# Cross-attention on eight cores: second query stack copied ahead of most keys, key stack in parts, and three score rows moved into round 0

### What is the reference?

```python
q = hidden_state @ Wq + bq
k = encoder_hidden_state @ Wk + bk
v = encoder_hidden_state @ Wv + bv
q = q.reshape(b, l, KVH, GROUPS, HD).transpose(0, 2, 3, 1, 4)
k = k.reshape(b, s, KVH, HD).transpose(0, 2, 1, 3)
v = v.reshape(b, s, KVH, HD).transpose(0, 2, 1, 3)
scores = jnp.einsum('bkgld,bksd->bkgls', q, k) * scale
scores = scores + encoder_attention_mask[:, :, None, :, :]
attn = jax.nn.softmax(scores, axis=-1)
out = jnp.einsum('bkgls,bksd->bkgld', attn, v)
out = out.transpose(0, 3, 1, 2, 4).reshape(b, l, H)
out = out @ Wo + bo
x = out + hidden_state
return (x - mu) * jax.lax.rsqrt(var + EPS) * gamma + beta
```

### What was edited?

- `stack_q(1)`, the copies of the second queries, is issued after the key parts of the groups 0, 1 and 5 instead of after all eight. The other high key parts follow it, and then the other low ones. High and low parts have semaphores of their own, in five sets; the third q weights' split on ScalarE waits for the high parts alone.
- The first maxima are transposed into `sc_q[1]` instead of `misc`, the low part of them is made within the last v tile, and the third q projection no longer waits for them; the second row of round 1 does.
- The mask check's product moves eight products ahead of where it was.
- Two rows instead of five stand between the halves of the third q projection; round 0 takes 19 rows instead of 16, two more at its first step and one more at its fifth.

```diff
--- before.py
+++ after.py
@@ -48,12 +48,12 @@
 Q_AT = (6, 7, 0, 1)
 Q_OUT_AT, WQ_HI_AT, WQ_LO_AT = 1, 7, 2
 
-ROWS_AT = [(1, 3, 2, 2, 1, 2, 2, 3)] * 5 + [(1, 3, 2, 2, 1, 3, 2, 2), (1, 2, 2, 2, 2, 0, 0, 0), (0,) * 8]
-LEAD = 7
+ROWS_AT = [(3, 3, 2, 2, 2, 2, 2, 3)] + [(1, 3, 2, 2, 1, 2, 2, 3)] * 4 + [(1, 3, 2, 2, 1, 3, 2, 2), (1, 2, 2, 2, 2, 0, 0, 0), (0,) * 8]
+LEADS = [4] + [7] * (NX - 1)
 Q_FIRST = 3
 
 V_ROWS = ((0, 0, 0), (0, 0, 0), (1, 1, 1), (1, 1, 1), (1, 1, 1), (1, 1, 1), (1, 1, 1), (1, 1, 1))
-Q2_ROWS = (3, 2)
+Q2_ROWS = (1, 1)
 EARLY_ROWS = 12
 K_FIRST = 4
 
@@ -90,7 +90,7 @@
 
 def ahead(x, s):
 
-    at = [LEAD + sum(ROWS_AT[x][:s]) + r for r in range(ROWS_AT[x][s])]
+    at = [LEADS[x] + sum(ROWS_AT[x][:s]) + r for r in range(ROWS_AT[x][s])]
     return [(x + 1 + a // ROWS, a % ROWS) for a in at if x + 1 + a // ROWS < NX]
 
 
@@ -204,7 +204,7 @@
         wq_hi_done, wq_lo_done, wv_hi_done, wv_lo_done = sem("wq_hi_done"), sem("wq_lo_done"), sem("wv_hi_done"), sem("wv_lo_done")
         q_projected, k_projected, v_projected = sem("q_projected"), sem("k_projected"), sem("v_projected")
         q_out1, q_out2, k_out1, k_out2, v_added = sem("q_out1"), sem("q_out2"), sem("k_out1"), sem("k_out2"), sem("v_added")
-        k_loaded = sems("k_loaded", 4)
+        k_hi_loaded, k_lo_loaded = sems("k_hi_loaded", 5), sems("k_lo_loaded", 5)
         bks_set, consts_set, ones_set = sem("bks_set"), sem("consts_set"), sem("ones_set")
         mask_summed, mask_met, flag_step = sem("mask_summed"), sem("mask_met"), sem("flag_step")
 
@@ -224,8 +224,8 @@
 
         LAST = NX - 1
         ALL_ROWS = NX * ROWS
-        K_SETS = ((0, 1), (1, 4), (4, 6), (6, 8))
-        K_SET_OF = [i for i, (a, b) in enumerate(K_SETS) for _ in range(a, b)]
+        K_LO_SETS = ((0,), (1, 5), (2, 6), (3, 7), (4,))
+        K_LO_SET_OF = {g: i for i, groups in enumerate(K_LO_SETS) for g in groups}
 
         sum_parts = lambda x: (ST - 1,) if ADDS[x] > CHAINS[x] else (ST - 1, *range(CHAINS[x] + 1, ST - 2), CHAINS[x])
         wq_slot = lambda m: (m - 1) % 2 if m > 0 else 0
@@ -240,10 +240,6 @@
 
             at, start = ST * x + s, ST * (LAST - 1) + WIDE_AT
             return at == start if first else at >= start
-
-        def max_bank(x):
-
-            return misc if x == 0 else sc_q[1]
 
         def scaled(x):
 
@@ -284,13 +280,20 @@
             sp.wait_ge(kv_lo_done, 3 * (CT - 2))
             sp.dma_start(wv_raw[:], wv).then_inc(wv_in, 16)
 
-            def stack_k(i):
-
-                first, end = K_SETS[i]
-                for g in range(first, end):
+            def stack_k_hi(i):
+
+                halves = len(K_LO_SETS[i])
+                for half in range(halves):
+                    g = i + 4 * half
                     at = g * D % P
-                    for row, part in enumerate((k_out_hi, k_out_lo, k_out_hi)):
-                        sp.dma_start(f32(k_stack[row * D:(row + 1) * D, g]), f32(part[at:at + D, g * D // P])).then_inc(k_loaded[i], 16)
+                    for row in (0, 2):
+                        sp.dma_start(f32(k_stack[row * D:(row + 1) * D, g]), f32(k_out_hi[at:at + D, g * D // P])).then_inc(k_hi_loaded[i], 16)
+
+            def stack_k_lo(i):
+
+                for g in K_LO_SETS[i]:
+                    at = g * D % P
+                    sp.dma_start(f32(k_stack[D:2 * D, g]), f32(k_out_lo[at:at + D, g * D // P])).then_inc(k_lo_loaded[i], 16)
 
             def stack_q(m):
 
@@ -320,15 +323,19 @@
             stack_q(0)
             sp.wait_ge(x_lo_done, X_PIECES)
             sp.wait_ge(k_out2, 2)
-            stack_k(0)
+            stack_k_hi(0)
+            stack_k_lo(0)
             load_wq(2)
-            stack_k(1)
-            load_mask(3)
             sp.wait_ge(wv_lo_done, 1)
             sp.wait_ge(k_out2, 4)
-            stack_k(2)
-            stack_k(3)
+            stack_k_hi(1)
+            stack_k_lo(1)
+            load_mask(3)
             stack_q(1)
+            for i in range(2, 5):
+                stack_k_hi(i)
+            for i in range(2, 5):
+                stack_k_lo(i)
             load_wq(3)
             store_max(0)
             for x in range(NX):
@@ -362,9 +369,7 @@
                 size = len(terms) // QUARTERS
                 if part == 0:
                     pe.wait_ge(wq_lo_done, m + 1)
-                    if m == 2:
-                        pe.wait_ge(max_ready, 1)
-                    elif m > 2:
+                    if m > 2:
                         pe.wait_ge(q_out2, m)
                         wait(pe, o_lo_done, m - 3)
                 if m == 0:
@@ -400,11 +405,12 @@
                 t, h = divmod(r, HEADS)
                 if r == 0:
                     pe.wait_ge(q_loaded[x % 3], ring(x, 3, 192))
-                    first, end = K_SETS[K_SET_OF[x]]
-                    pe.wait_ge(k_loaded[K_SET_OF[x]], 48 * (end - first))
+                    i = K_LO_SET_OF[x]
+                    pe.wait_ge(k_lo_loaded[i], 16 * len(K_LO_SETS[i]))
+                    pe.wait_ge(k_hi_loaded[i], 32 * len(K_LO_SETS[i]))
                     if x == 0:
                         pe.wait_ge(k_out2, 4)
-                elif r == 1 and x > 1:
+                elif r == 1 and x > 0:
                     pe.wait_ge(max_ready, x)
                 wait(pe, q_maxed, ROWS * x + r - 1)
                 for f in range(2):
@@ -416,7 +422,7 @@
 
                 pe.wait_ge(q_maxed, ROWS * (x + 1))
                 start = x % 2 * ROWS
-                nc.tensor.transpose(max_bank(x)[0:MAX_WIDE, 0:P], row_max[:, start:start + MAX_WIDE], ident[:]).then_inc(max_turned, 1)
+                nc.tensor.transpose(sc_q[1][0:MAX_WIDE, 0:P], row_max[:, start:start + MAX_WIDE], ident[:]).then_inc(max_turned, 1)
 
             def score_rows(*place):
                 for x, r in first_rows(*place):
@@ -438,14 +444,15 @@
                         last.then_inc(v_projected, 1)
                     if n % CT == CT - 1:
                         score_rows("v", t, n // CT)
+                    if t == ST - 1 and n == CT - 1:
+                        pe.wait_ge(v_added, 6)
+                        pe.wait_ge(ones_set, 1)
+                        pe.wait_ge(mask_summed, NC * TT)
+                        nc.tensor.matmul(out_ps[0:D, 0:TT * NC], ones[:], mask_abs[:], start=True, stop=True).then_inc(mask_met, 1)
                     if t == ST - 1 and n == 2 * CT - 1:
-                        pe.wait_ge(v_added, 6)
                         pe.wait_ge(consts_set, 2)
                         pe.wait_ge(consts_in, 48)
                         turn_max(0)
-                        pe.wait_ge(ones_set, 1)
-                        pe.wait_ge(mask_summed, NC * TT)
-                        nc.tensor.matmul(out_ps[0:D, 0:TT * NC], ones[:], mask_abs[:], start=True, stop=True).then_inc(mask_met, 1)
             for part in range(len(Q2_ROWS)):
                 q_terms(2, part)
                 score_rows("q", 2, part)
@@ -589,8 +596,8 @@
                 if m == 1:
                     act.wait_ge(q_projected, 1)
                 elif m == 2:
-                    for i, (first, end) in enumerate(K_SETS):
-                        act.wait_ge(k_loaded[i], 48 * (end - first))
+                    for i, loaded in enumerate(k_hi_loaded):
+                        act.wait_ge(loaded, 32 * len(K_LO_SETS[i]))
                 else:
                     wait(act, q_projected, m - 1)
                 nc.scalar.activation(wq_hi[wq_slot(m)][:], wq_raw[:], ACT.Copy).then_inc(wq_hi_done, 1)
@@ -648,7 +655,7 @@
                 act.wait_ge(max_turned, x + 1)
                 if x > 1:
                     act.wait_ge(nm_loaded[(x - 2) % 3], ring(x - 2, 3, 32))
-                nc.scalar.activation(neg_max_t[max_rows(x), 0], max_bank(x)[max_rows(x), 0:P], ACT.Copy, scale=-1.0).then_inc(max_high, 1)
+                nc.scalar.activation(neg_max_t[max_rows(x), 0], sc_q[1][max_rows(x), 0:P], ACT.Copy, scale=-1.0).then_inc(max_high, 1)
 
             def load_mask(n):
 
@@ -810,8 +817,8 @@
                     dve.wait_ge(consts_set, 1)
                 early = x == 0 and r < EARLY_ROWS
                 if (x, r) == (0, EARLY_ROWS + 1):
-                    for i in range(2):
-                        dve.wait_ge(k_loaded[i], 48 * (K_SETS[i][1] - K_SETS[i][0]))
+                    for i in range(4):
+                        dve.wait_ge(k_lo_loaded[i], 16 * len(K_LO_SETS[i]))
                 if x >= 2 and r == 0:
                     dve.wait_ge(max_turned, x - 1)
                 wait_before(dve, q_scored, ROWS * x + r + 1, seen)
@@ -822,7 +829,7 @@
             def low_max(x):
 
                 dve.wait_ge(max_high, x + 1)
-                nc.vector.scalar_tensor_tensor(neg_max_t[max_rows(x), 1], max_bank(x)[max_rows(x), 0:P], -1.0,
+                nc.vector.scalar_tensor_tensor(neg_max_t[max_rows(x), 1], sc_q[1][max_rows(x), 0:P], -1.0,
```

(9 more changed lines are left out.)

### Where does the old version spend its time?

The page is one execution under the profiler, slowest core; times in us unless marked ns, Lnnn a source line. Parts: engine busy times, 40 slices in busy tenths (PEclk is TensorE's granted clock), DMA queues, the critical chain, the costliest instruction groups (busy, mean ns, idle before and its releaser), DMA issues.

```text
span 386.4 us, 5135 instructions; the slowest of 8 cores (380.3 to 386.4 us)
## 1 busy us (share of the span) xinstructions
PE 360.9 (93%) x1826; PEld 221.5 (57%) x1826; DVE 297.0 (77%) x432; ACT 196.4 (51%) x356; POOL 224.2 (58%) x93
## 2 busy tenths in 40 slices
PE   2999999878989999999999999999899999999992
PEld 2868999655546546544654653654444343478881
DVE  2685589754867996998899799797797547994974
ACT  4666421103665665666666556556575796521000
POOL 0000700000599799799799979979968949960000
PEclk9999999869999999999999999999899999999997
DMA  6999698400130040032013003002495230000121
GB/s 191 281 296 313 191 233 199 117 3 2 35 104 0 4 134 2 3 75 64 1 37 102 0 6 79 2 2 68 113 293 209 71 150 0 2 0 2 55 109 54
DMA packets 16173, 34.78 MB, mean 90 GB/s; under 512 B 3472, under 2 KB 5008, under 8 KB 15888
## 3 DMA queue, kind: packets, MB, share of 16 engines
q1 hardware_dynamic: 16144, 34.42, 30.5%
HBM read 22.75 MB, written 2.10 MB: 64 GB/s over the span
## 4 chain that ended last, share of the span: by engine, by line
PE 58%; SPq 15%; DVE 15%; issue 6%; DMA 4%; ACT 1%; DVEq 0%
PE sc_k L464 12%; PE sc_q L411 12%; PE out_misc L475 11%; PE out_misc L374 8%; SPq L303 8%; DVE junk L818 5%; SPq L293 4%; PE sc_q L555 3%; DMA x_raw<-xT 3%; PE out_misc L555 3%; PE sc_k L555 3%; PE sc_q L389 2%; DMA q_stack<-q_out_lo 2%; DVE wo_hi L868 1%; PE out_misc L488 1%
## 5 line engine op out<-in xcount | busy, mean ns | idle before, releaser
L742 POOL TENSOR_TENSOR probs<-probs 128x1024 f32<-128x1024 f32 x84 | 204.8, 2458 | 79.5 <-PE out_misc L475 63.1
L818 DVE CUSTOM_DVE_ANT_0 junk<-sc_q,mask_q 128x1024 bf16<-128x1024 f32 x122 | 145.3, 1219 | 40.8 <-PE sc_q L411 38.0
L669 ACT ACTIVATE probs<-sc_k 128x512 f32<-128x512 f32 x236 | 128.4, 597 | 85.9 <-PE sc_k L464 85.5
L411 PE MATMUL sc_q<-k_stack,q_stack 96*128 96x512 f32 x256 | 79.7, 413 | 6.7 <-DMA q_stack<-q_out_lo 2.9
L464 PE MATMUL sc_k<-q_stack,k_stack 98*128 98x512 f32 x236 | 84.7, 435 | 1.0 <-ACT probs L669 1.0
L464 PEld LDWEIGHTS sc_k<-q_stack,k_stack 98*128 98x128 f32 x236 | 40.1, 190 | 61.7 <-ACT probs L669 54.9
L475 PE MATMUL out_misc<-probs,v_sb 128*32 128x512 f32 x512 | 68.8, 609 | 0.1
L411 PEld LDWEIGHTS sc_q<-k_stack,q_stack 96*128 96x128 f32 x256 | 47.3, 196 | 22.9 <-DVE row_max L818 7.3
L735 POOL MEMSET k_stack<- 2x8192 f32 x1 | 6.9, 6933 | 40.4 <-DVE wv_lo L796 40.4
L859 DVE TENSOR_TENSOR probs<-probs 128x1024 f32<-128x1024 f32 x14 | 25.0, 1822 | 5.0 <-PE out_misc L475 5.0
L475 PEld LDWEIGHTS out_misc<-probs,v_sb 128*32 128x32 f32 x512 | 10.1, 108 | 20.2 <-issue 19.7
(11 more groups left out here) (113 smaller groups left out, 469.8 us busy)
## 6 DMA issues: line engine op xcount, KB each, us to landing
ctx_raw<-ctxT SPq DMA_DIRECT2D x16, 256.0 KB, 9.0
wq_raw<-wq SPq DMA_DIRECT2D x8, 512.0 KB, 3.7
q_stack<-q_out_hi SPq DMA_DIRECT2D x64, 64.0 KB, 2.0
wo_raw<-wo SPq DMA_DIRECT2D x8, 512.0 KB, 9.5
x_raw<-xT SPq DMA_DIRECT2D x4, 512.0 KB, 10.0
mask_q<-mask SPq DMA_DIRECT2D x4, 512.0 KB, 12.1
q_stack<-q_out_lo SPq DMA_DIRECT2D x32, 64.0 KB, 2.0
k_stack<-k_out_hi SPq DMA_DIRECT2D x16, 128.0 KB, 3.4
```

The costliest lines, as they stand in the source:

```text
L411: last = nc.tensor.matmul(sc_q[r % 2][:, f * CH:(f + 1) * CH], q_stack[x % 3][0:R3, h, t * P:(t + 1) * P], k_stack[0:R3, x, f * CH:(f + 1) ...
L669: nc.scalar.activation(probs[:, s, h], k_bank(x, s, h), ACT.Exp).then_inc(exp_done, 1)
L742: nc.gpsimd.tensor_tensor(flat(to)[:, cols], flat(tile)[:, cols], flat(to)[:, cols], ALU.add).then_inc(key_added, 1)
L818: nc.vector.tensor_tensor_reduce(out=(early_junk if early and r % 2 else junk[r % 2])[:], in0=sc_q[r % 2][:], in1=mask_q[:, t], scale=1.0, ...
```

### How long did it take before?

| what | value |
|---|---|
| time, median of 3 runs | 387.27 us (386.67 to 389.91) |
| the profiled execution's own time | 388.15 us |
| its span, slowest core (core 6) | 386.4 us (all cores 380.3 to 386.4) |
| granted TensorE clock by core | 0.977 (core 6) to 0.997 (core 2) |
| busy share of TensorE, VectorE, ScalarE, GpSimd | 93%, 77%, 51%, 58% |
| chain that ended last | TensorE 58%, SyncE's queue 15%, VectorE 15%, issue 6%, DMA 4% |

### Faster or slower?

Slower: a run takes 0.51% more time than it did.

The change made the kernel 0.5% slower: 389.0 us against 387.12 us (medians of 17 and 20 runs; 389.4 us with all 20 runs of the changed kernel), ratio 1.0051 with a 95% interval of 1.0029 to 1.0073. That is about 2.0 us (0.0051 x 387). The profiled execution took 388.47 us; its slowest core is core 2 with a span of 386.7 us. Runs in which one die shows a lower clock and a longer span than the other are left out of every comparison here, which leaves three of the experiments with two runs and no interval.

What follows compares the result with a forecast made beforehand. At 60 to 90 us SyncE's small copies and VectorE were taken as the bound. Old waits give way to an earlier one; three rows fewer gain 3.7 us, partly returned in round 0: net about 1.5, 385.8 us, range 381.5 to 390.

Steps and rivals of the forecast that it cites:

- The shift of the last high part by seven copies: Before the third weights' split: the last high key part goes out seven copies later, 7 x 0.63 = 4.4 us.
- VectorE's split was forecast near 72 us: VectorE's split of the third query weights moves from 67.58 to near 72 us; VectorE waits about 4.4 us.
- The third projection starts near 80.5, as before: After the split (1.2 us), row maxima and a small addition, the third projection starts near 80.5 us (before: 80.71).
- the old waits: TensorE's waits before round 0, 1.76 us each for second queries and first maxima; forecast replaced by one further ahead.
- the rival way to slower: TensorE's 4 to 5 us pause drops every core's clock; round 0 ends later, 391.5 us; slower by over 1%: 0.16.
- Round 0 was forecast to begin 3.7 us nearer to the third projection: Three rows fewer before round 0, 3 x 1.22 = 3.7 us sooner.
- VectorE's spare time hides perhaps half: In round 0, VectorE's spare time hides perhaps half of the three returned rows, 1.22 us each.

### Why was the prediction wrong?

The forecast was 385.8 us, 1.5 us faster; the kernel came out 2.0 us (0.5%) slower. The main cause is the order of the copies. The second queries' twelve copies went ahead of ten high and five low key parts, and VectorE needed both kinds: the high ones before it can split the third q weights (they are stored over `k_out_hi`), the low ones before its next scratch tile, which lies over `k_out_lo`. It stood still for 2.5 to 5.1 us, TensorE with it, and TensorE came back at the lower clock (0.50 in the five microseconds after it on core 2, the slowest of the profiled execution). With the second queries alone put back behind all key parts the kernel took 383.2 us, 0.9% less than the kernel before, and the stretch from the v products to the third projection fell from 38.1 to 33.6 us.

Step by step:

- The shift of the last high part by seven copies, about 4.4 us, held: on the mean of the cores its copy ended 4.5 us later (63.7 and 68.2 us). ScalarE was forecast to start on the third weights near 70.9 us and started at 71.69, VectorE's split was forecast near 72 us and started at 72.78 (core 2). On the mean of the cores the split moved from 68.0 to 71.4 us, 3.4 us rather than 4.4, as the time from that copy to ScalarE's start fell from 3.2 to 2.1 us; why it fell is open.
- "The third projection starts near 80.5, as before" failed, and is the step that turned the sign. The forecast had 8.5 us from the split to the projection (72 to 80.5), where core 6 had taken 13.1 us before, so that the old waits would pay for the shift. But core 6 was no measure for the others: six of the eight cores had taken 10.1 to 10.7 us, as most of them never waited for the second queries. And the sum had VectorE's rows (each the maximum of one block of query scores) alone in it; the lower clock of TensorE after the pause had a price only in the rival way to slower. On core 2 the v products of 256 columns start 0.21 us apart at a clock of 0.50 and 0.12 us apart at 1.00, and VectorE waited 1.33 and 1.72 us for TensorE between its rows. The length came to 10.6 us on the mean of the cores, against 10.9 before; with the second queries behind all key parts, without the pause, it was 8.7. So the projection started at 82.0 us on the mean, not at 78.9 as before. Of these 3.1 us 0.7 lie ahead of the first v product (43.8 for 43.1 us), before the copies that were moved.
- That the low parts are waited for as well was not seen at all. It added 0.8 us at most on any core while the high parts came last, but with the high parts copied first the wait moved to the low ones (4.16 us on core 2) and the kernel was 0.5% slower than before all the same (387.6 us; 385.9 for the kernel before beside it).
- Round 0 was forecast to begin 3.7 us nearer to the third projection, for three rows fewer; it began 4.1 us nearer. That the two agree is luck. With the rows alone put back the stretch was 6.4 us instead of 3.7, so the rows gave 2.7 us. The other 1.4 us are a matter of the clock: before, three cores with a clock of 1.00 took 6.5 us for this stretch and the other five 7.7 to 8.8.
- "VectorE's spare time hides perhaps half" of the three rows in round 0 failed in size: round 0 to its transpose grew by 4.8 us, more than the 3.7 us that the rows take in all. VectorE pauses for 2.8 us behind its branch on the mask flag, just where two of the rows were put, TensorE waits 2.1 to 2.4 us for them, and its clock falls a second time. With the branch left out the same rows cost 0.35 us, and the kernel took 383.7 and 384.5 us, against 385.2 to 387.2 for the kernel before beside it. In the kernel before, leaving the branch out changes this stage by nothing, so the cost came with the rows. This is the second cause, of nearly the size of the first in the stages (4.4 and 4.5 us). Either one taken away alone made the kernel faster than before; both together were not run.
- The way to slower that was named, a pause that lowers the clock on every core, is what happened: over 75 to 100 us no core kept 1.00, where three had before. It was priced at 391.5 us and came to 389.0; part of it is the second fall of the clock, behind the branch, which that rival did not have in it.
- What was undervalued is the rest of the change. With the second queries behind all key parts, the stretch up to the third projection, which has none of the moved rows in it, is 1.4 to 2.2 us shorter than in the two profiled executions without the change (33.6 for 34.9 and 35.8). The wait for the first maxima, 1.76 us on every core before, is 0.5 to 0.6 us in it, which makes 1.2 us of the difference. These parts of the change were not run alone.

### What carries over to other kernels?

When copies are put in another order on a queue that issues one after the other, list everything that waits for the ones moved back, down to the buffers that share their memory: the first wait hides the second. Price a pause of TensorE with the slower work after it, and on the mean of the cores, not on the one core that the page shows. Work that is moved into a stage should not stand right behind a branch of its engine: a pause there is free only while nobody needs that engine.

### What did the runs show of the hardware?

The branch itself is short (0.07 us), but VectorE does nothing for 2.8 to 2.9 us between the last row ahead of the rounds and the first one in them (2.0 to 2.4 us in the kernel before). On core 0 the DMA rows of this pause, from 88.5 to 91.5 us, hold instructions and nothing else (queue, kind: packets, MB, share of 16 engines):

```profile
DMA packets 2, 0.02 MB, mean 5 GB/s; under 512 B 0, under 2 KB 0, under 8 KB 0
## 3 DMA queue, kind: packets, MB, share of 16 engines
q14 instruction: 2, 0.02, 1.5%
```

The Trainium skill, "Runtime: NRT & Kernel Launch", section "Instruction fetch mechanics", says that a taken branch to a place outside the instructions at hand makes the engine fetch them by DMA before it goes on. The two instruction packets inside the pause, and its absence when the branch is left out, agree with that. They do not show it outright: both packets start in the first microsecond of the pause, instruction packets also move where there is no pause (one between 86 and 89 us on core 0 of the kernel without the branch), and no run here moved the branch's target.

TensorE's clock did not follow the length of a wait alone. In one execution of the kernel with all keys copied first, the wait behind the branch was 2.27 us on core 6 and 2.36 us on core 2. The stages that hold it (window, length, busy us of TensorE, its weight loads, VectorE, ScalarE and GpSimd, granted clock, DMA share, GB/s), core 6 first:

```profile
85.00:90.00 5.00, 2.90 (x12) 1.10 (x12) 3.61 (x6) 1.34 (x3) 0.00 (x0) 0.75 0.01 2
```

```profile
85.00:90.00 5.00, 3.18 (x17) 1.73 (x18) 3.52 (x6) 1.62 (x4) 0.00 (x0) 1.00 0.01 2
```

One core's clock fell to 0.75 on the mean of the window and the other's stayed at 1.00. In the same execution core 4 kept 1.00 too (wait 2.19 us) and the other five fell. Round 0 to its transpose took 23.5 us on the two cores that kept it and 24.8 to 25.0 us on the six others, so by an estimate from these lengths the fall cost 1.4 us there. The price of a pause is a spread over cores, and the time is that of the slowest one.
